# Gated delta as one block of 16 heads, with products of split parts, transposed outputs and decay rows from DRAM; a scan and layer norms on two engines

## The diff under test

Both loops are unrolled into one block each, without a barrier between heads or sequences. In the gated delta the projections become three products of parts rounded to a shorter format; q and k are read from the convolution's buffer, no longer copied; the decay rows lie in DRAM, are loaded over all partitions and masked by GpSimd, where TensorE spread them before; GpSimd scales q by the decay; the outputs are made transposed, so that their own transposes go; sums of squares are matmuls with one column; a head's product with the output weights follows the key products of the next head. In the scan a unit has twice the width, GpSimd forms the inputs and every fourth output product. Layer norms write half of their tiles on ScalarE, and the masks of a later attention are built during the input's load.

```diff
-            for m in range(TILES):
-                nc.vector.tensor_scalar(normed[:, m, :], src[:, m, :], mv[:, m, 0:1], rstd[:, m:m + 1],
-                                        ALU.subtract, ALU.mult).then_inc(s.normed_ready, 1)
+            nc.vector.scalar_tensor_tensor(out=shift[:, :], in0=mv[:, :, 0], scalar=-1.0, in1=rstd[:, :], op0=ALU.mult,
+                                           op1=ALU.mult).then_inc(s.scales_ready, 1)
+            for m in range(0, TILES, 2):
+                nc.vector.scalar_tensor_tensor(out=normed[:, m, :], in0=src[:, m, :], scalar=mv[:, m, 0:1],
+                                               in1=rstd[:, m:m + 1].to_broadcast([P, D]), op0=ALU.subtract,
+                                               op1=ALU.mult).then_inc(s.even_ready, 1)
...
+            act.wait_ge(s.scales_ready, 1)
+            for m in range(1, TILES, 2):
+                nc.scalar.activation(normed[:, m, :], src[:, m, :], ACT.Identity, scale=rstd[:, m:m + 1],
+                                     bias=shift[:, m:m + 1]).then_inc(s.odd_ready, 1)
...
-def load_input(nc, x, zeros, src, slots):
+def load_input(nc, c, x, zeros, src, slots):
+    QB, G = 80, 16
+    mask, mask_t = c.window_mask, c.window_mask_t
...
+    BY_POOL = 4
...
-        with nc.Fori(0, BATCH) as b:
...
+                def decay_out(g):
+                    b, n = divmod(g, N)
+                    if n == 0:
+                        act.wait_ge(s.sum_ready, b + 1)
+                    if g >= 3:
+                        act.wait_ge(s.state_ready, g - 2)
+                    nc.scalar.activation(decay[:, g % 3, 0:BANK], delta[:, b % 2, 0:BANK], ACT.Exp,
+                                         scale=a_neg[:, 0, n:n + 1])
+                    nc.scalar.activation(decay[:, g % 3, BANK + 1:WIDE], delta[:, b % 2, BANK + 1:WIDE], ACT.Exp,
...
+                def drive_out(g):
+                    b = g // N
+                    if g % N == 0:
+                        pool.wait_ge(s.delta_ready, b + 1)
+                    pool.wait_ge(s.b_out, g + 1)
+                    if g >= 3:
+                        pool.wait_ge(s.state_ready, g - 2)
+                    nc.gpsimd.tensor_tensor(pair(drive[:, g % 3, :]), pair(delta_x[:, b % 2, :]),
+                                            b_row[:, g % 4:g % 4 + 1, :].to_broadcast([P, KD, BANK]), ALU.mult)\
+                        .then_inc(s.drive_ready, 1)
+                def read_out(g):
+                    pool.wait_ge(s.c_out, pool_reads(g))
+                    pool.wait_ge(s.state_ready, g + 1)
+                    if g >= 3:
+                        pool.wait_ge(s.summed, g - 2)
+                    nc.gpsimd.tensor_tensor(pair(read[:, g % 3, :]), pair(state[:, g % 3, :]),
+                                            c_row[:, None, :].to_broadcast([P, KD, BANK]), ALU.mult)\
+                        .then_inc(s.pool_read, 1)
...
+                def scan(g):
+                    dve.wait_ge(s.decay_ready, g + 1)
+                    dve.wait_ge(s.drive_ready, g + 1)
+                    if g >= 3:
+                        wait_read(dve, g - 3)
+                    nc.vector.tensor_tensor_scan(state[:, g % 3, :], decay[:, g % 3, :], drive[:, g % 3, :],
+                                                 0.0, ALU.mult, ALU.add).then_inc(s.state_ready, 1)
+                def read_out(g):
+                    dve.wait_ge(s.state_ready, g + 1)
+                    dve.wait_ge(s.spread_c, g + 1)
+                    if g >= 3:
+                        dve.wait_ge(s.summed, g - 2)
+                    nc.vector.tensor_tensor(pair(read[:, g % 3, :]), pair(state[:, g % 3, :]),
+                                            psum[:, 1 + g % 2:2 + g % 2, :].to_broadcast([P, KD, BANK]), ALU.mult)\
+                        .then_inc(s.dve_read, 1)
...
-                        nc.vector.tensor_tensor(drive[:, u % 2, :], delta_x[:, k, :], psum[:, 3 * (n % 2), :],
-                                                ALU.mult).then_inc(s.drive_ready, 1)
...
-        window_masks(nc, mask, mask_t)
...
-        def project(pe, s, u):
-            b, kind = divmod(u, 3)
-            if u >= 2:
-                pe.wait_ge(s.conv_done, u - 1)
-            for q in range(KD):
-                mm = nc.tensor.matmul(psum[:, 4 + u % 2, :], w_qkv[:, q, kind, :],
-                                      normed_t[:, q, b * SEQ:(b + 1) * SEQ], start=(q == 0), stop=(q == KD - 1))
-            mm.then_inc(s.projected, 1)
...
+                def load_decay(h):
+                    if h > 0:
+                        sp.wait_ge(s.q_scaled, BATCH * h)
+                    sp.dma_start(decay_rows.rearrange("p b t -> p (b t)"), w.rows[1, h, :].partition_broadcast(P))\
+                        .then_inc(s.decay_in, 16)
...
+                def mask_rows(h):
+                    pool.wait_ge(s.log_in, 16 * (h + 1))
+                    rows = log_rows[:, :, :].rearrange("p b (g i) -> p (b g) i", i=P)
+                    nc.gpsimd.tensor_tensor(rows, rows, c.decay_mask[:, None, :].to_broadcast([P, TILES, P]), ALU.add)\
+                        .then_inc(s.masked, 1)
...
+                    for b in range(BATCH):
+                        nc.gpsimd.tensor_tensor(of(h, b, Q), of(h, b, Q), decay_rows[:, b, :], ALU.mult)\
+                            .then_inc(s.q_scaled, 1)
...
+                def split_product(out, parts, q, moving):
+                    for n, (a, e) in enumerate(PAIRS):
+                        mm = nc.tensor.matmul(out, parts[a][:, q, :], tokens[e][:, q, moving], start=(q == 0 and n == 0),
+                                              stop=(q == KD - 1 and n == 2))
+                    return mm
+                def project(h, u):
+                    b, kind = divmod(u, 3)
+                    if u == 0:
+                        pe.wait_ge(s.qkv_ready, h + 1)
+                    if UNITS * h + u >= 2:
+                        pe.wait_ge(s.conv_done, UNITS * h + u - 1)
+                    parts = [t[:, :, kind, :] for t in w_qkv]
+                    for q in range(KD):
+                        mm = split_product(psum[:, 4 + u % 2, :], parts, q, slice(b * SEQ, (b + 1) * SEQ))
+                    mm.then_inc(s.projected, 1)
+                def norm_sums(h, b):
+                    if b == 0 and h > 0:
+                        pe.wait_ge(s.logs_read, h)
+                    pe.wait_ge(s.squared, BATCH * h + b + 1)
+                    for a in range(2):
+                        for t in range(BT):
+                            mm = nc.tensor.matmul(sums(a * TILES + b * BT + t, 1), square[:, a, t * P:(t + 1) * P],
+                                                  c.ones[:, 0:1], start=True, stop=True)
+                    mm.then_inc(s.norm_sums, 1)
+                def power(h, ch):
+                    pe.wait_ge(s.oz_squared, NCHUNK * h + ch + 1)
+                    for b in range(BATCH):
+                        mm = nc.tensor.matmul(powers(ch * BATCH + b, 1), square_o[:, b, :],
+                                              c.ones[:, 0:1], start=True, stop=True)
+                    mm.then_inc(s.power_psum, 1)
+                def out_fill(h, i):
+                    ch, j = divmod(i, 2)
+                    if i == 0:
+                        pe.wait_ge(s.out_scaled, h + 1)
+                        pe.wait_ge(s.oz_ready, NCHUNK * (h + 1))
+                    if i >= 3:
+                        pe.wait_ge(s.added, FILLS * h + i - 2)
+                    for e in range(2):
+                        mm = nc.tensor.matmul(psum[:, 2 * (i % 3), e * D:(e + 1) * D], oz_t[:, ch, 2 * j + e, :],
+                                              w_out[:, :], start=True, stop=True)
+                    mm.then_inc(s.out_psum, 1)
...
-        with nc.Fori(0, H) as h:
-            with signals(nc, NAMES) as s, nc.Block() as block:
...
+                for h in HEADS:
...
                             mm = nc.tensor.matmul(psum[:, 2 * g + 1, b * P:(b + 1) * P], k, k, start=True, stop=True)
                         mm.then_inc(s.key_products, 1)
-                        nc.tensor.matmul(psum[:, 2 * g, :], c.ident_b[:, :],
-                                         c.decay_mask[:, None, :].to_broadcast([P, BATCH, P]), start=True, stop=False)
-                        for b in range(BATCH):
-                            m = b * BT + g
-                            mm = nc.tensor.matmul(psum[:, 2 * g, b * P:(b + 1) * P],
-                                                  gate[:, LOG_DECAY, m:m + 1].to_broadcast([P, P]), c.ident[:, :],
-                                                  start=False, stop=(b == BATCH - 1))
-                        mm.then_inc(s.decay_psum, 1)
+                    if h > 0:
+                        for i in range(FILLS):
+                            out_fill(h - 1, i)
+                        pe.wait_ge(s.added, FILLS * h)
+                    pe.wait_ge(s.logs_read, h + 1)
...
```

(197 more changed lines are left out.)

1107 lines of the change are left out of this document (579 added, 528 removed).

## The computation

```python
def step(S, inp):                      # gated delta, for each of 16 heads
    q_t, k_t, v_t, g_t, b_t = inp
    S = S * jnp.exp(g_t)[..., None, None]
    kv_mem = jnp.einsum('bhk,bhkv->bhv', k_t, S)
    delta = (v_t - kv_mem) * b_t[..., None]
    S = S + jnp.einsum('bhk,bhv->bhkv', k_t, delta)
    o_t = jnp.einsum('bhk,bhkv->bhv', q_t, S)
    return (S, o_t)
...
o = o * jax.nn.silu(z)
var = jnp.mean(o * o, axis=-1, keepdims=True)
o = o * lax.rsqrt(var + EPS) * norm_weight
return o.reshape(Bs, Ts, VAL_DIM) @ W_out
...
def step(h, inp):                      # selective scan
    Ab_t, bx_t, c_t = inp
    h = Ab_t * h + bx_t
    y_t = jnp.einsum('bdn,bn->bd', h, c_t)
    return (h, y_t)
...
x = x + _L0_attn_a_ref(_layernorm(x, axis=-1), ...)
x = x + _L0_ffn_ref(_layernorm(x, axis=-1), ...)
x = x + _L0_attn_b_ref(_layernorm(x, axis=-1), ...)
```

## Where the time went without the edit

| | us |
|---|---|
| median of 3 runs (4766.57 to 4780.97) | 4776.95 |
| the profiled execution | 4779.19 |
| span of its profile | 4777.4 |
| TensorE busy in the span | 3899.7 (82%) |
| VectorE busy | 2859.1 (60%) |
| ScalarE busy | 1667.0 (35%) |
| GpSimd busy | 645.8 (14%) |

### Its profile

One profiled execution on the slowest core, in us unless ns is written; L12 is line 12 of the kernel. 1 busy time (PEld: TensorE's weight loads), 2 busy tenths in 40 slices (PEclk: granted clock), 3 DMA queues, 4 the chain that ended last, 5 costly groups with the idle time before them and its releaser, 6 DMA issues. The chain is left out here.

```text
span 4777.4 us, 63375 instructions
## 1 busy us (share of the span) xinstructions
PE 3899.7 (82%) x23405; PEld 3030.6 (63%) x23438; DVE 2859.1 (60%) x5383; ACT 1667.0 (35%) x3244; POOL 645.8 (14%) x566
## 2 busy tenths in 40 slices
PE   4888888888888889886677767488599968969998
PEld 2677777666666677774522245376488855647887
DVE  4666666666665666666478873444566665546665
ACT  2555455555554555453322223122111113421111
POOL 0111111111111111113100022400311020021110
PEclk7999999999999999997888878588699988979999
DMA  1000000000000000002200012554100014310000
GB/s 48 7 6 6 6 6 6 6 6 6 5 5 6 6 1 6 6 6 82 66 0 0 0 56 91 126 133 105 57 21 7 1 42 130 88 40 27 21 7 18
DMA packets 121403, 149.96 MB, mean 31 GB/s; under 512 B 47104, under 2 KB 94112, under 8 KB 121184
## 3 DMA queue, kind: packets, MB, share of 16 engines
q1 hardware_dynamic: 118176, 139.49, 10.5%
q0 software_dynamic: 3072, 8.39, 0.5%
HBM read 99.66 MB, written 46.87 MB: 31 GB/s over the span
## 5 line engine op out<-in xcount | busy, mean ns | idle before, releaser
L2850 DVE SCALAR_TENSOR_TENSOR conv<-psum,w_conv,conv 128x511 f32<-128x511 f32 (+2 forms) x612 | 451.4, 747 | 142.0 <-ACT conv L2843 127.6
L2836 PE MATMUL psum<-normed_t,w_qkv 128*128 128x512 f32 x816 | 391.2, 603 | 20.5 <-DVE conv L2850 11.7
L923 ACT ACTIVATE silu<-psum 128x512 f32<-128x512 f32 x192 | 114.8, 598 | 763.8 <-PE psum L860 763.7
L3281 DVE COPY_PREDICATED inv_t<-below_t,psum 128x512 f32<-128x512 int8 x192 | 140.5, 732 | 303.4 <-PE psum L3060 302.0
L993 DVE TENSOR_TENSOR product<-silu,psum 128x512 f32<-128x512 f32 x192 | 131.8, 687 | 307.5 <-ACT silu L923 306.1
L2843 ACT ACTIVATE conv<-psum,w_conv 128x512 f32<-128x512 f32 x204 | 139.1, 683 | 391.0 <-PE psum L2836 390.8
L882 PE MATMUL psum<-downh,hiddenl 128*128 128x256 f32 x768 | 220.8, 288 | 25.0 <-DVE x L983 16.4
L2836 PEld LDWEIGHTS psum<-normed_t,w_qkv 128*128 128x128 f32 x816 | 141.2, 193 | 129.1 <-issue 102.7
L882 PE MATMUL psum<-downh,hiddenh 128*128 128x256 f32 x768 | 219.2, 285 | 0.0
L882 PE MATMUL psum<-downl,hiddenh 128*128 128x256 f32 x768 | 219.1, 285 | 0.0
L3053 PE MATMUL psum<-inv_t,lower 128*128 128x128 f32 x1536 | 218.8, 289 | 0.0
(11 more groups left out here) (548 smaller groups left out, 9962.5 us busy)
## 6 DMA issues: line engine op xcount, KB each, us to landing
ks<-L_attn_a_stack_k SPq DMA_DIRECT2D x32, 448.0 KB, 7.1
raw<-L_ffn_experts SPq DMA_DIRECT2D x16, 768.0 KB, 4.5
L_attn_a_stack_k<-flat_k SPq DMA_DIRECT2D x24, 392.0 KB, 6.0
qs<-L_attn_a_stack_q SPq DMA_DIRECT2D x32, 280.0 KB, 5.8
qs<-L_attn_b_stack_q SPq DMA_DIRECT2D x32, 256.0 KB, 4.5
ks<-L_attn_b_stack_k SPq DMA_DIRECT2D x32, 256.0 KB, 4.9
w_qkv<-L_attn_a_W_qkv SPq DMA_DIRECT2D x51, 128.0 KB, 2.3
raw<-L_ffn_w_gate SPq DMA_DIRECT2D x8, 768.0 KB, 4.6
```

What stands on the lines that cost most here:

```text
L923: nc.scalar.activation(silu[:, u % 2, :], psum[:, u % 2, :], ACT.Silu).then_inc(s.silu_ready, 1)
L2836: mm = nc.tensor.matmul(psum[:, 4 + u % 2, :], w_qkv[:, q, kind, :], normed_t[:, q, b * SEQ:(b + 1) * SEQ], start=(q == 0), stop=(q == KD ...
L2850: ins = nc.vector.scalar_tensor_tensor(out=conv[:, u, back:SEQ], in0=psum[:, 4 + u % 2, 0:SEQ - back], scalar=w_conv[:, u % 3, TAPS - 1 - ...
L3281: nc.vector.copy_predicated(inv_t[:, g, :, :], below_t[:, n:n + 1, :].to_broadcast([P, BATCH, P]), psum[:, 2 * g + 1, :].rearrange(bank4, ...
```

## Measured

Faster: a run takes 4.8% less time than it did.

The changed kernel takes 4544.4 us (median of 4 runs, 4542.54 to 4549.45), where the one before takes 4775.4: a ratio of 0.9521, 95% interval 0.9504 to 0.9539. It is faster by 231 us; the forecast was 420 us. The time lies above the stated range of 4260 to 4460 us.

The account below looks back on a forecast made before the run. It took a gated delta head as a chain through TensorE, VectorE and ScalarE, and the scan as bound by VectorE: 4777 - 192 - 64 - 106 - 40 - 20 = 4355 us, with 4260 to 4460 us holding 8 times in 10.

Parts of the forecast that it names:

- 256 us in the gated delta: Gated delta stage: 192 us from shorter edges of 16 heads and 64 us from split projections.
- 146 us in the scan: Selective scan: 106 us from work moved off VectorE and 40 us from overlapping the set-up of three sequences.
- 20 us in norms and masks: Layer norms and attention masks: about 20 us less, given without a breakdown.
- one of the scan's three operations and a quarter of another go to GpSimd: Selective scan: VectorE's 327 us fall to 221, 106 us less; GpSimd's 168 us stay below that.
- The 40 us for overlapped set-ups: Selective scan: overlapping the set-up of three sequences saves an estimated 40 us.
- An operation of GpSimd: Selective scan: 1.05 us per 512 elements, so about 2.1 us each and about 168 us in all.
- The edge of a head: Gated delta, last projection to next head's last "lower" tile: 39.5 us before, 12 us less per head, 192 us for 16.
- The 27 us estimated for the new edge: Gated delta edge: what stays is projection, convolution, square, norm, two logarithms and exponentials, and interleaved adds.
- The split products: Gated delta projections: six split matmuls take 1.4 us, four took 1.88; 4 us per head counted, 64 us in all.
- The loading of the decay rows: Gated delta: 2 MB per head, loaded and masked late, could hold each head 30 us more, ending at about 4835 us.

## Afterwards

### Why the prediction was right in direction and wrong in size

The prediction said faster, by 420 us: 256 us in the gated delta, 146 us in the scan, 20 us in norms and masks. Measured were 231 us. Of what is missing, about 155 us belong to the scan, which gained nothing, and 46 us to the gated delta.

**What made the kernel faster: the gated delta.** Its stage went from 2157.2 to 1946.9 us, 210 us, and with only the scan put back to that of before the kernel still took 4540.2 us against 4544.4. A head went from 128.0 to 116.0 us; 9.6 us of the 12 lie at the edge between two heads (from the last projection of one to the last "lower" tile of the next), where the barrier, the copies and the decay matmuls were and where the output product now runs inside the next head's start. How much each of these gave was not tried. The last head gave another 22 us: the loop of before projected a seventeenth head that nobody used. Without one, the chunks (of 128 tokens) of the last head follow each other after 6.5 us; before, after 11.2 to 12.0 us.

**The step that failed: one of the scan's three operations and a quarter of another go to GpSimd, 221 us of work stay on VectorE, and GpSimd's 168 us run beside them.** It priced each engine alone and put nothing for the two together. VectorE's scan reads two inputs from SBUF, and so does GpSimd's product; run together they took turns. A scan took 2.28 us with GpSimd silent and 3.47 us in the mean of those that overlapped with GpSimd, up to 4.36; GpSimd's input product 2.34 us alone and up to 4.35. VectorE's scans and outputs filled 271 us, not 221, and GpSimd's products 261 us, not 168. The stage, forecast at 279 us, took 434.2, where it was 425.3 before. With the inputs and all outputs moved back to VectorE, in the new structure, nearly every scan took 2.28 us, the stage 377.4 us and the kernel 4492.55: what GpSimd took off VectorE cost 57 us more than leaving it there.

The Trainium skill says this in "SBUF — State Buffer", section "Who interferes with whom": "A DVE instruction with two SBUF inputs contends with a GpSimd instruction that reads SBUF" (DVE is VectorE), while one with at most one SBUF input, outside the two-port modes, does not. The trace agrees: the output product with one input in PSUM took 1.19 us with and without GpSimd beside it (1.186 to 1.222 in all 48). The same page of the Trainium skill, in "SBUF: two separate sides", calls the shared pair of ports a lock that whichever starts first holds for the whole instruction. The timeline agrees: all 57 scans that began during an operation of GpSimd ended 2.14 or 2.15 us after it, and the 41 operations of GpSimd that began during a scan ended 2.13 to 2.17 us after that scan.

**The second miss in the same step: the waits.** With each scan replaced by two products that read one input from PSUM, and everything else in place, GpSimd's product fell to 2.36 us, yet the stage took 368.8 us. So taking turns held about 65 us of the missing 155, and about 90 us are waits that the prediction did not count. TensorE's granted clock over the stage rose in that run from 0.75 to 0.82, and what of the 65 us comes through it was not separated. VectorE idled 76 us there between its units for ScalarE's decays, which stand behind copies that wait for TensorE's sums; this is read from the waits, and no run took them away. The 40 us for overlapped set-ups came in part: in that run a sequence of 16 units took 75.0 to 80.5 us while the next one was set up beside it, and 68.7 us where none was (first unit's start to the sixteenth's). So the set-ups cost about 27 us inside the loop and, by the trace, 52 us outside it, where the stage of before spent 98 us beyond its 327 us of VectorE work. As an estimate from these lengths, the overlap gave about 20 of the 40 us, and some 70 of the 90 us lie in the loop of each unit.

**Terms that were mis-sized.** An operation of GpSimd: 2.1 us forecast, 2.34 us measured with nothing beside it. The edge of a head: 12 us less forecast, 9.6 measured. TensorE was idle for 3.41 us while the last square was made; its granted clock was 1.00 before (1140 to 1160 us) and 0.59 from 1164 to 1174 us, most of it at the lower of its two levels (1.2 in place of 2.4 GHz), so that the 16 sums of squares that took 1.84 us just before took 3.57, and the key products 6.04 us where as many query products took 3.74. The 27 us estimated for the new edge named no price for that, though the clock fell there before the change too (0.53 from 1026 to 1034 us). The split products: 4 us per head forecast from 6 us less TensorE work; measured were 2.5 us in the stretch of the chunks. The length of TensorE's products does not explain them: with a third of the split products left out that stretch lost 1.4 us, the chunks still followed each other after 11.2 us, and the edge, with more of it at the lower clock, took 1.0 us more, so that six heads took 696.2 us as with all. A tap of VectorE's convolution left out returned 3.4 of 9.0 us. The chunks wait for the work on the next head that runs between them (projections, convolution, squares), without which they follow each other after 6.5 us; neither the shorter products nor the tap left out came near that, and which of the operations that went gave the 2.5 us was not tried.

**What held.** The loading of the decay rows was named as the strongest way to the other side; they landed 4.9 and 4.7 us after issue, well ahead of their use. The masks' stage lost 16.8 us and the other stages 12 together, against 20 forecast; stages that no run changed, such as the window attention, differ by up to 14 us from run to run (365.3 us in one, 379.0 in another), so these are only roughly known.

### What to carry to other kernels

Before elementwise work goes from VectorE to GpSimd, count the inputs from SBUF on either side: where both have two, their times add up instead of overlapping, and leaving the work on VectorE can be faster. An operand in PSUM takes VectorE out of the contest. And a busy share of 89% on an engine that does not pace the stage is no price: taking away a third of TensorE's split products gave a head nothing back.

### What was not expected of the hardware

The wait for the other engine stands in the record as busy time of the instruction: VectorE's scan grew from 2.28 to 4.36 us without any idle time in front, and the stage showed more busy VectorE than it had work. A matmul with one moving column cost here as much as one with 128, each with a weight load of its own: 16 of them took 1.84 us, 32 with 128 columns 3.74 us, 0.115 and 0.117 us each.
